# Three of four token groups take x already transposed from DRAM and normalise it on GpSimd

## The diff under test

The host gives a second copy of x, `x_turned`, with the channels on the partitions. For groups 1 to 3 the normalised rows and the transposes are gone. VectorE still computes each token's scale and shift. The SyncE queue stores them to DRAM (32 bytes per partition) and reads them back so that every partition holds all 512 pairs (512 KB in all, into `ln`). It loads the group's part of `x_turned` (512 KB) once the present group's scan matmuls are done, since the tile shares its place with `yT_lo`. GpSimd then does four 128x512 operations per group, two multiplications and two additions, ahead of its work on the scan, with the scales read at a stride of 8 elements. `xT_hi` and `xT_lo` are made from the result in SBUF rather than from PSUM. The clearing stores are split: three go first, three behind the first load of `x_turned`, and three behind the store of `opposite`. Group 0 is as it was.

```diff
@@ -141,6 +141,7 @@
         yT_lo = nc.alloc_sbuf_tensor_at("yT_lo", [P, KC, GT], F32R, offset=y_at + KC * GT * 4)
         gu_factors = nc.alloc_sbuf_tensor_at("gu_factors", [P, 4, D], F32, offset=y_at)
         down_factors = nc.alloc_sbuf_tensor_at("down_factors", [P, 2, D], F32, offset=y_at + 4 * D * 4)
+        turned = nc.alloc_sbuf_tensor_at("turned", [P, KC, GT], F32, offset=y_at + KC * GT * 4)
         scan_part = nc.alloc_sbuf_tensor_at("scan_part", [P, TILES, D], F32, offset=y_at)
         z_hi = yT_hi[:, :, :].rearrange("p k (b d) -> p k b d", b=GB)
         z_lo = yT_lo[:, :, :].rearrange("p k (b d) -> p k b d", b=GB)
...
@@ -193,13 +194,14 @@
                    for n in ("gate6", "gate7", "gate0")]
         fetched = [over(f"fetched{g}", *PAIRS_AT[g], D, TILES)[:, :].rearrange("p (t d) -> p t d", t=TILES)
                    for g in range(LAST + 1)]
+        scale_rows = ln[:, :, :].rearrange("q t d -> q (t d)").rearrange("q (p j t) -> q j t p", j=2, t=TILES)
         att = ln[:, :, :].rearrange("p (c b) t -> p c b t", c=KC)
         att_late = ln[:, :, :].rearrange("p (b c) t -> p c b t", c=KC)
 
         stats0 = sb("stats0", [P, TILES, 6])
         mv0 = sb("mv0", [P, TILES, 2])
-        rstd0 = sb("rstd0", [P, TILES])
-        shift0 = sb("shift0", [P, TILES])
+        scale0 = sb("scale0", [P, 2, TILES])
+        rstd0, shift0 = scale0[:, 0, :], scale0[:, 1, :]
         stats_h = sb("stats_h", [P, TILES, 6])
         mv_h = sb("mv_h", [P, TILES, 2])
         rstd_h = sb("rstd_h", [P, TILES])
...
@@ -463,12 +470,34 @@
 
             sp.dma_start(first_rows[:, 0, :], weights[0, FIRST_MATS:MATS, 0:D]).then_inc(first_rows_loaded, 16)
             sp.wait_ge(zero_made, 1)
-            for e in range(E + 1):
+
+            def clear(e):
                 empty = sorted_rows[e * REGION:min((e + 1) * REGION, E * REGION + P), :].rearrange("(n p) d -> p n d", p=P)
                 sp.dma_start(empty, weighted[0][:, 0:1, :].broadcast_to([P, empty.shape[1], D + 1])).then_inc(cleared, 16)
 
+            def spread_scales(g):
+
+                sp.wait_ge(x_shift_ready, g + 1)
+                sp.dma_start(scales[g - 1, :, :], scale0[:, :, :].rearrange("p j t -> p (j t)")).then_inc(scales_stored, 16)
+                sp.wait_ge(scales_stored, 16 * g)
+                sp.dma_start(ln[:, :, :].rearrange("q t d -> q (t d)"),
+                             scales[g - 1:g, :, :].rearrange("a p j -> a (p j)").partition_broadcast(P))\
+                    .then_inc(scales_spread, 16)
+
+            def load_turned(g):
+                sp.wait_ge(h_ps, at(g - 1, 2, 2))
+                sp.dma_start(turned[:, :, :], x_turned[:, :, g * GT:(g + 1) * GT]).then_inc(turned_loaded, 16)
+
+            for e in range(3):
+                clear(e)
+            spread_scales(1)
+            load_turned(1)
+            for e in range(3, 6):
+                clear(e)
             sp.wait_ge(rows_turned, 1)
             sp.dma_start(opposite[:, :], first_rows[:, 1, :]).then_inc(opposite_stored, 16)
+            for e in range(6, E + 1):
+                clear(e)
 
             def store_part(g):
                 for t in range(TILES):
...
@@ -489,7 +518,8 @@
                 store_part(g)
                 for half in range(2):
                     load_x(sp, g + 2, half)
-
+                spread_scales(g + 2)
+                load_turned(g + 2)
 
             sp.wait_ge(table_ready, 1)
             _, at_row = nc.values_load_multi_w_load_instructions(
...
@@ -551,8 +581,7 @@
                                     channel_multiplier=1).then_inc(const_made, 1)
 
             def add_beta(g):
-                pool.wait_ge(xn_ready, at(g, 2, 2))
-                pool.wait_ge(xn_act_ready, at(g, 2, 2))
+                pool.wait_ge(x_shift_ready, at(g, 1, 1))
                 for half in range(2):
                     pool.wait_ge(x_loaded[half], at(g, 16, 16))
                 for t in range(TILES):
...
@@ -600,6 +629,20 @@
                     nc.gpsimd.dma_start(w_raw[:, FIRST_MATS:MATS, k * D:(k + 1) * D],
                                         opposite[:, :].unsqueeze(0).broadcast_to([P, E, D]), accum_op=ALU.add)\
                         .then_inc(centred, 16)
+
+            def norm_turned(g):
+                pool.wait_ge(scales_spread, 16 * g)
+                pool.wait_ge(turned_loaded, 16 * g)
+
+                def by_tile(k):
+                    return turned[:, k, :].rearrange("q (t p) -> q t p", t=TILES)
+                for k in range(KC):
+                    nc.gpsimd.tensor_tensor(by_tile(k), by_tile(k), scale_rows[:, 0, :, :], ALU.mult)\
+                        .then_inc(turned_scaled, 1)
+                for k in range(KC):
+                    pool.wait_ge(turned_scaled, at(g - 1, KC, k + 1))
+                    nc.gpsimd.tensor_tensor(by_tile(k), by_tile(k), scale_rows[:, 1, :, :], ALU.add)\
+                        .then_inc(turned_normed, 1)
 
             def scan_add(g):
 
...
@@ -690,6 +733,8 @@
                     pool.wait_ge(down_ps, at(LAST, 2 * E, 4))
                     nc.gpsimd.iota(spare_row, pattern=[[P, 32]], base=0, channel_multiplier=1,
                                    allow_small_or_imprecise_dtypes=True).then_inc(ids_made, 1)
+                if g < LAST:
+                    norm_turned(g + 1)
                 scan_add(g)
                 if 0 < g < LAST:
                     add_beta(g + 1)
...
@@ -1034,9 +1079,6 @@
                     if g == LAST and e == E - 1:
                         unit(2, owners)
                         unit(3, owners)
-                    if e == E - 1 and nxt is not None:
-                        pe.wait_ge(scan_normed, at(g, TILES, TILES))
-                        transpose_x(nxt)
                 down(g, E - 1)
                 if nxt is not None:
                     pe.wait_ge(silu_ready, at(g, 2 * E, 2 * E))
...
@@ -1115,9 +1157,14 @@
                 copy(w_raw[:, WHERE[LORA_NAMES[i]], :], LORA_PS[i][:, :]).then_inc(lora_held, 1)
 
             def x_high(g):
+                if g:
+                    act.wait_ge(gu_ps, at(g - 1, 4 * E, 4 * E))
                 for k in range(KC):
-                    act.wait_ge(xT_ps, at(g, KC, k + 1))
-                    copy(xT_hi[:, k, :], MT[k][:, :]).then_inc(xT_hi_ready, 1)
+                    if g:
+                        act.wait_ge(turned_normed, at(g - 1, KC, k + 1))
+                    else:
+                        act.wait_ge(xT_ps, k + 1)
+                    copy(xT_hi[:, k, :], turned[:, k, :] if g else MT[k][:, :]).then_inc(xT_hi_ready, 1)
 
             def z_high(g):
                 for b in range(GB):
...
@@ -1162,10 +1209,10 @@
                                          ACT.Identity, scale=rstd_h[:, t:t + 1], bias=shift_h[:, t:t + 1])\
                         .then_inc(scan_normed, 1)
 
-            def x_norm(g):
-                act.wait_ge(x_shift_ready, at(g, 1, 1))
+            def x_norm():
+                act.wait_ge(x_shift_ready, 1)
                 for t in (2, 3):
-                    nc.scalar.activation(ln[:, t, :], norm_source(g)[:, t, :], ACT.Identity, scale=rstd0[:, t:t + 1],
+                    nc.scalar.activation(ln[:, t, :], rows[0][:, t, :], ACT.Identity, scale=rstd0[:, t:t + 1],
                                          bias=shift0[:, t:t + 1]).then_inc(xn_act_ready, 1)
 
             act.wait_ge(small_loaded, 16)
...
@@ -1278,8 +1325,6 @@
                     if g == LAST and e == E - 1:
                         unit(2)
                         unit(3)
-                    if e == NORM_AT[g] + 1 and nxt is not None:
-                        x_norm(nxt)
                     if e == SCAN_AT[g]:
                         z_high(g)
                     if g == 0:
...
@@ -1404,14 +1449,16 @@
                     dve.wait_ge(table_loaded, 1)
                 v.scalar_tensor_tensor(shift0[:, :], mv0[:, :, 0], -1.0, rstd0[:, :], ALU.mult, ALU.mult)\
                     .then_inc(x_shift_ready, 1)
+                if g:
+                    return
                 for t in range(2):
-                    v.tensor_scalar(ln[:, t, :], norm_source(g)[:, t, :], mv0[:, t, 0:1], rstd0[:, t:t + 1],
+                    v.tensor_scalar(ln[:, t, :], rows[0][:, t, :], mv0[:, t, 0:1], rstd0[:, t:t + 1],
                                     ALU.subtract, ALU.mult).then_inc(xn_ready, 1)
 
             def x_low(g):
                 for k in range(KC):
                     dve.wait_ge(xT_hi_ready, at(g, KC, k + 1))
-                    low(xT_lo[:, k, :], MT[k][:, :], xT_hi[:, k, :]).then_inc(xT_lo_ready, 1)
+                    low(xT_lo[:, k, :], turned[:, k, :] if g else MT[k][:, :], xT_hi[:, k, :]).then_inc(xT_lo_ready, 1)
 
             def z_low(g):
                 for b in range(GB):
...
@@ -1969,6 +2016,7 @@
                            axis=1)
     arrays = {
         "x": a(L0_attn_x).reshape(BATCH * TIME, D),
```

(23 more changed lines are left out.)

## The program it belongs to

```python
xn = _layernorm(x, axis=-1)                       # (x - mean) / sqrt(var + 1e-5), per token
x = x + attn0(xn) + ffn0(xn)
# attn0: z = xn @ W.T; h = z + a sum of four decaying scans of z over time;
#        gamma * (h - mean) * rsqrt(var + 1e-5) + beta, per token
# ffn0:  8 experts, every token through all of them, weighted by a router on xn:
#        silu(xn @ Wg) * (xn @ Wu) @ Wd, two of the experts with low-rank additions
yn = _layernorm(x, axis=-1)
x = x + attn1(yn) + ffn1(yn)
# attn1: r, k, v projections, a decaying scan over time, a norm over time and channels, a projection
# ffn1:  each token goes through its 2 best experts of 8
```

## Baseline

| | |
|---|---|
| median of 3 runs | 425.29 us (425.28, 425.29, 425.77) |
| span of the profiled execution | 425.3 us |
| TensorE (PE) busy | 413.8 us, 97% |
| VectorE (DVE) busy | 344.0 us, 81% |
| ScalarE (ACT) busy | 182.6 us, 43% |
| GpSimd (POOL) busy | 168.9 us, 40% |
| granted TensorE clock from group 0's end to group 2's, by stretches of 4 us | 1.00 |
| load of a part of x, 256 KB, issue to landing | 3.3 us (median of 7) |
| a low part on GpSimd, 128x512 (line 566) | 1,469 ns (mean of 35) |
| statistics of the scan's result (line 1375), first start | 73.8 us |
| GpSimd's multiplication by gamma in group 0 | starts at 79.10 us, 2.83 us |
| GpSimd's addition of the scan in group 0 | starts at 83.85 us, 3.14 us |
| VectorE's two last additions to the rows of group 0 | start at 86.42 and 88.00 us |
| stores that clear `sorted_rows` | 8 of 1,542 KB and one of 128.5 KB, 19.3 us median to landing |

### Profiler output for the unedited kernel

One profiled execution on the slowest core, in us unless ns is written; L12 is line 12 of the kernel. 1 busy time (PEld: TensorE's weight loads), 2 busy tenths in 40 slices (PEclk: granted clock), 3 DMA queues, 4 the chain that ended last, 5 costly groups with the idle time before them and its releaser, 6 DMA issues.

```text
span 425.3 us, 7364 instructions
## 1 busy us (share of the span) xinstructions
PE 413.8 (97%) x2456; PEld 360.6 (85%) x2456; DVE 344.0 (81%) x1073; ACT 182.6 (43%) x358; POOL 168.9 (40%) x196
## 2 busy tenths in 40 slices
PE   8999999999999999999999999999999999999992
PEld 6688888978889988878889989788889888999872
DVE  6799998898997678989966888899779666668785
ACT  4745454443263536342536143524462253524130
POOL 1556369642136102510154716010720064455662
PEclk9999999999999999999999999999999999999998
DMA  8992699970771220000021300000202933522278
GB/s 275 414 317 97 192 277 279 280 192 0 105 132 64 83 68 0 2 0 2 12 88 42 108 2 0 2 2 0 88 13 72 262 124 117 150 74 88 76 217 289
DMA packets 32453, 48.97 MB, mean 115 GB/s; under 512 B 2728, under 2 KB 26560, under 8 KB 31904
## 3 DMA queue, kind: packets, MB, share of 16 engines
q1 hardware_dynamic: 26128, 36.27, 28.0%
q0 software_dynamic: 5296, 11.42, 10.5%
q10 hardware_dynamic: 992, 0.81, 0.6%
HBM read 24.83 MB, written 23.66 MB: 114 GB/s over the span
## 4 chain that ended last, share of the span: by engine, by line
PE 81%; DVE 9%; DMA 4%; issue 2%; POOL 1%; ACT 1%; DVEq 0%; SPq 0%; POOLq 0%
PE D L740 25%; PE G L740 21%; PE U L740 21%; PE M L740 8%; DMA fetched<-returned 3%; PE D L771 1%; DVE mid_lo L1388 1%; PE M L890 1%; DVE mid L1511 1%; DVE rows L1525 1%; DVE carry_gain L1762 1%; PE M L865 1%; DMA rows<-x 1%; DVE gamma L1764 1%; PE M L763 1%
## 5 line engine op out<-in xcount | busy, mean ns | idle before, releaser
L740 PE MATMUL D<-w_hi,mid_hi 128*128 128x256 f32 x260 | 74.2, 285 | 0.2 <-DVE rows L1525 0.2
L740 PE MATMUL D<-w_hi,mid_lo 128*128 128x256 f32 x260 | 73.5, 283 | 0.0
L740 PE MATMUL D<-w_lo,mid_hi 128*128 128x256 f32 x260 | 73.5, 283 | 0.0
L1131 ACT ACTIVATE mid<-G 128x512 f32<-128x512 f32 x64 | 38.0, 596 | 69.7 <-PE G L740 44.3
L1511 DVE TENSOR_TENSOR mid<-mid,U 128x512 f32<-128x512 f32 x64 | 43.0, 684 | 22.7 <-PE U L740 10.2
L1525 DVE SCALAR_TENSOR_TENSOR rows<-D,weight,rows 128x256 f32<-128x256 f32 x128 | 54.0, 476 | 8.8 <-remote 6.3
L566 POOL TENSOR_TENSOR w_lo<-w_raw,w_hi 128x512 fp32r<-128x512 f32 x35 | 50.3, 1469 | 23.0 <-ACT w_hi L1098 12.2
L1098 ACT ACTIVATE mid_hi<-mid 128x512 fp32r<-128x512 f32 x64 | 39.9, 631 | 38.8 <-DVE mid L1511 37.0
L1388 DVE TENSOR_TENSOR mid_lo<-mid,mid_hi 128x512 fp32r<-128x512 f32 x64 | 49.4, 793 | 4.6 <-ACT mid_hi L1098 3.3
L740 PEld LDWEIGHTS D<-w_hi,mid_hi 128*128 128x128 f32 x260 | 49.7, 191 | 2.1 <-issue 1.3
L740 PE MATMUL G<-xT_hi,w_hi 128*128 128x512 f32 x126 | 50.2, 398 | 0.3 <-POOL w_lo L566 0.3
(11 more groups left out here) (360 smaller groups left out, 939.3 us busy)
## 6 DMA issues: line engine op xcount, KB each, us to landing
sorted_rows<-weighted SPq DMA_DIRECT2D x8, 1542.0 KB, 19.3
stage<-sorted_rows SPq DMA_DIRECT2D x31, 128.5 KB, 2.5
w_raw<-weights SPq DMA_DIRECT2D x2, 1280.0 KB, 14.9
w_raw<-weights SPq DMA_DIRECT2D x2, 1024.0 KB, 23.8
w_raw<-opposite POOLq DMA_DIRECT2D x2, 1024.0 KB
fetched<-returned SPq DMA_DIRECT2D x4, 512.0 KB, 7.2
rows<-x SPq DMA_DIRECT2D x7, 256.0 KB, 3.3
w_raw<-weights SPq DMA_DIRECT2D x2, 768.0 KB, 8.7
```

The costliest lines, as they stand in the source:

```text
L740: ins = nc.tensor.matmul(out_ap, a, b, start=(first and n == 0), stop=(last and n == 3 * len(pairs) - 1))
L1131: nc.scalar.activation(mid[:, c, :], GU[2 * c][:, :], ACT.Silu).then_inc(silu_ready, 1)
```

## Expected

The prediction took TensorE to bound the kernel, with the transposes' gain not arriving. Lateness at the group ends, +0.5 +0.5 +1.4 = +2.4 us, led to 427.8 us, range 424.6 to 431.5.

## Timing with the edit

The kernel now needs 4.0% more time.

The changed kernel takes 443.03 us (441.72 to 443.42, 4 runs) against 425.53 us (425.28 to 425.77, 4 runs) before: a ratio of 1.0405, 95% interval 1.0391 to 1.0419, 17.5 us slower. The prediction was 427.8 us, with a range up to 431.5.

What follows compares the result with a forecast made beforehand.

Steps and rivals of the forecast that it cites:

- the additions of GpSimd: Ends of groups 1 and 2: first half done at 174.6 us, VectorE needs it at 174.12, 0.5 us late each.
- the gain of the removed transposes: TensorE, 8 transposes fewer per group: about 0.9 us each, 2.7 us over three groups, expected not to arrive.
- the wait that was named: TensorE at the transpose of y, group ends: it would come 0.9 us early and wait for VectorE's y norm.
- the premise: VectorE's sequence before the y norm (last additions, statistics, norm) doesn't hang on the removed transposes.
- the sum: GpSimd, group 1: scan matmuls end 160.5 us, load 165.0, four operations 170.2, gamma 173.0, addition's first half 174.6.
- the scan's end: Group 1, where the load of turned x can begin: about 160.5 us, from 73.8 us in group 0 plus 86.7 us.
- a slower strided read: GpSimd's four operations: with it, or at 1.47 us instead of 1.30 us each, every group loses 0.7 us more.
- group 0 would be 1.4 us late: End of group 0: load 78.3 us, operations 83.5, gamma 86.3, addition 89.4, against a need at 88.00 us.
- the clearing stores and the scales' round trip: The later clears should end around 105 us, ahead of the weighing that needs them; the round trip got no figure.

## Review

### Why the prediction was wrong

**The main cause.** The prediction expected the additions of GpSimd to come 0.5 to 1.4 us late at each end of a group and the kernel to take 427.8 us; it took 443.0 us. GpSimd's four new 128x512 operations per group stand ahead of its work on the scan, and VectorE needs that work for the y norm, for which TensorE then waits. With one-word stores in place of the four operations the kernel took 428.4 instead of 443.0 us. With memsets that read nothing, which kept GpSimd about as long (6.4 us in groups 0 and 1; the operations 6.2 and 6.9 us), it took 438.9 us, so 10.5 of the 14.6 us come with GpSimd's time in its order of work. Some 2.5 of these 10.5 us are TensorE's clock, which fell behind its waits at two ends (an estimate, worked out like the one on the clock below). The other 4 us fit what the memsets don't do: they don't hold up VectorE's statistics in group 0, where the end of the group cost 6.07 us with the operations and 3.19 us with the memsets. In group 1 VectorE's two low parts of `mid`, both inputs in SBUF, took 1.35 and 1.31 us beside the operations, 0.69 and 0.68 us beside the memsets; the ends cost 4.62 and 3.79 us.

**That the gain of the removed transposes would not arrive: so it came, but not by the wait that was named.** The prediction said that TensorE, 0.9 us early at each end, would wait for the y norm, as VectorE's sequence doesn't depend on those transposes. With the four operations left out and the low part of x read from PSUM again, the kernel without the transposes took 425.49 us, the kernel before 425.50 us in the same runs. But that run's profile has no wait of TensorE for the y norm, and the premise was wrong. VectorE did wait for `xT_hi`, which is made from the transposes, and without them it does not; before, then in that run:

```profile
172.82 1.29 DVE L1388 TENSOR_TENSOR xT_lo<-M,xT_hi 128x512 fp32r<-128x512 f32 x2 [0.19 <-ACT xT_hi L1098]
```

```profile
172.25 1.28 DVE L1429 TENSOR_TENSOR xT_lo<-M,xT_hi 128x512 fp32r<-128x512 f32 x2
```

The y norm of group 1 starts at 178.90 instead of 179.59 us there, ahead of `transpose_y` at 179.59 us. At the place of the removed transposes TensorE stands still for 0.33 us (the next matmul starts 0.45 us behind the last one, 0.12 us elsewhere), and the profile names nothing that it waits for. At the ends of the groups 0.29, 0.39 and 0.37 us were gained, not 0.9 us, and the time does not show even these. So this forecast held in the time and in part by luck.

**That GpSimd's additions would come late: right. By 0.5 us: the sum was mis-sized, and here the prediction failed.** In group 1 they came 4.4 us late (VectorE at 183.99 us, which would be 179.55 us had it kept its distance from the scan). Term by term:

| from the scan's end on, group 1 | predicted | measured |
|---|---|---|
| load of turned x, until GpSimd starts | 4.5 us | 4.86 us (171.52 - 166.66) |
| four operations | 5.2 us | 6.88 us (178.40 - 171.52) |
| multiplication by gamma | 2.83 us | 4.13 us (182.53 - 178.40) |
| first half of the addition | 1.6 us | 1.46 us (183.99 - 182.53) |
| VectorE's need in the profile before, counted from the scan's end | 13.6 us | 12.9 us (174.12 - 161.23) |

The two large misses, 1.7 and 1.3 us, are durations taken from rows where GpSimd read adjacent values and met little competition. A third, 0.7 us, is the scan's end, which was not read in group 1 but carried over from group 0 (160.5 instead of 161.23 us). The new operations read the scales one value in eight: with the scales side by side the multiplications took 1.29 us instead of 1.64 us, and the kernel 436.9 us. The prediction had named a slower strided read, but as a side note of 0.7 us per group, not as part of the sum. The Trainium skill, page "GPSIMD Engine Reference", section "Performance pitfalls for Q7 kernels", puts a read with steps over 8 bytes at about 50% more per element; the trace agrees in direction, with 27% for these two-input operations.

**A term was missing: GpSimd and VectorE hold each other up.** The multiplication by gamma grew from 2.83 to 4.17 us while VectorE made the low part of x. That instruction had one input in PSUM before; now both are in SBUF, and it took 1.18 us instead of 0.68 us. With the four operations out, this was the whole rest: the kernel took 428.44 us with the low part made from SBUF and 425.49 us with it made from PSUM. The Trainium skill, page "SBUF — State Buffer", section "Who interferes with whom", says that a VectorE instruction with two SBUF inputs contends with GpSimd instructions that read SBUF and not with those that only write it. Both halves show here: VectorE instructions on 4 values per partition, 0.16 us long, took up to 1.57 us beside the strided operations and 0.16 us beside the memsets. By that rule an instruction's length before is no estimate for it after once its source moves from PSUM to SBUF.

**That group 0 would be 1.4 us late: wrong, 6.07 us.** There the turned x lands at 77.1 us, while VectorE is still in the scan's statistics, a chain of instructions 0.16 us long. Four of them waited out one GpSimd operation each and ended the statistics at 83.6 instead of 78.3 us, which kept TensorE waiting 3.5 us. Starting the four operations behind the statistics cured that (78.97 us), but the additions then came late instead, and the kernel took 442.8 us: two limits lay one behind the other. The end of group 0 cost 5.34 us in that run; at the other ends a lower clock of TensorE took more than in the changed kernel.

**TensorE's clock, not in the prediction.** Behind two of its waits, in group 0 and in group 1, the granted clock is at half, 1.2 GHz, for some 3 us. Stretches behind them, after: us, TensorE, its weight loads, VectorE, ScalarE, GpSimd busy, granted clock, DMA share, GB/s.

```profile
84.00:86.00 2.00, 1.47 (x7) 1.50 (x8) 1.17 (x3) 2.00 (x6) 1.66 (x3) 0.50 1.08 309
...
188.00:190.00 2.00, 0.00 (x0) 0.00 (x0) 1.69 (x10) 0.17 (x1) 0.12 (x1) 0.93 0.00 0
190.00:192.00 2.00, 1.77 (x9) 1.74 (x10) 1.74 (x5) 0.00 (x0) 0.00 (x0) 0.50 0.00 0
192.00:194.00 2.00, 2.00 (x8) 1.57 (x8) 1.35 (x3) 1.60 (x3) 0.00 (x0) 0.71 0.00 0
```

In group 0 TensorE then waits for VectorE again (0.79 us for a low part of `mid`, 0.29 us for the y norm), so the lower clock does not set that end. In group 1 it does: from the start of `transpose_y` to the next gate product 4.88 us pass, in groups 0 and 2, at full clock, 3.94 us. Of these 0.94 us 0.5 lie in the 4.62 us lost at the end of group 1 and 0.4 behind the matmul that dates it, so in the 4.25 us of group 2. In group 2 the clock did not fall, behind a wait just as long (2.68 us against 2.69 us). The profiled execution has a mean clock of 0.987 and a span of 440.0 us, the three others 0.983 and 441.3 to 441.7 us, so the clock may have fallen once more in them, which is inferred from the mean alone.

**That the clearing stores and the scales' round trip stay off the path: right.** Both are as in the changed kernel in the run of 425.49 us, which leaves out the four operations and makes the low part of x from PSUM.

What stays open: how the 4 us between the operations and the memsets divide between held-up instructions and the stride; what holds TensorE for 0.33 us where the transposes were, and where the 0.3 to 0.4 us gained at each end are lost again; and why the profiled execution of the kernel before was 1.3 us above its usual span, which is more than those gains.

### What to carry to other kernels

An instruction moved to an idle engine is not free if that engine has work behind it that another engine waits for: lay the new work and the old between the moment its input lands and the moment its result is needed, here 12.5 us of GpSimd work into 8 us. Take its duration from rows with the same stride and the same company, and count again every VectorE instruction whose input moves from PSUM to SBUF. Follow an operand back before saying that a sequence doesn't depend on the removed work. And leave room in the forecast for TensorE's clock where the change makes TensorE wait: here one fall cost 0.9 to 1.5 us of the time behind the wait.

### What the runs showed of the hardware

- A GpSimd operation of 128x512 with a second input read at a step of 32 bytes: 1.64 us; the same with adjacent values: 1.29 us.
- A VectorE instruction on 4 values per partition with two inputs in SBUF (in the chain of the scan's statistics): 0.16 us alone, 1.19 to 1.57 us beside back-to-back GpSimd operations that read SBUF, about the length of one of them; 0.16 us beside GpSimd memsets.
- A VectorE subtraction of 128x512: 0.68 us with one input in PSUM, 1.08 to 1.22 us with both in SBUF while GpSimd was at work on SBUF tiles. How long it takes with both in SBUF and GpSimd idle was not singled out for this tile; the low part of `mid`, both inputs in SBUF, took 0.69 us at 82.23 us in the kernel before, where GpSimd stood still.
- A chain of GpSimd memsets of 128x512, each waiting for the last: 0.58 us apiece (6.37 us for 11).
- A VectorE `tensor_scalar` on 4 values per partition with a single input: 0.17 us alone; 0.48 us at 187.67 us after, where GpSimd's addition of beta ended at 188.11 us.
- TensorE's granted clock behind a wait of 2.7 us for the y norm, where it had been at full clock until then: it fell to half for some 3 us or longer at one of the two such waits of the changed kernel, at two of three with the memsets, at three of three with the operations behind the statistics.
